# The order of the first reads and transfers on two DMA queues in a split-precision field-fusion kernel

### What does this kernel compute?

```python
x_not = jnp.take(field_vectors, not_idx, axis=1)              # two negated fields
t = jnp.tanh(jax.nn.relu(x_not @ Wn1 + bn1) @ Wn2 + bn2)
iv = field_vectors.at[:, not_idx, :].set(t)

def pair_fuse(pairs, W1, b1, W2, b2):
    v = jnp.concatenate([jnp.take(iv, pairs[:, 0], axis=1), jnp.take(iv, pairs[:, 1], axis=1)], axis=-1)
    return jax.nn.relu(v @ W1 + b1) @ W2 + b2
and_out = pair_fuse(and_pairs, Wa1, ba1, Wa2, ba2)
or_out = pair_fuse(or_pairs, Wo1, bo1, Wo2, bo2)
processed = jnp.zeros((num_fields,)).at[and_pairs.reshape(-1)].set(1.0).at[or_pairs.reshape(-1)].set(1.0)
remaining = 1.0 - processed
sum_res = and_out.sum(axis=1) + or_out.sum(axis=1) + jnp.einsum('bfh,f->bh', iv, remaining)
return sum_res / (and_pairs.shape[0] + or_pairs.shape[0] + remaining.sum())
```

### Which lines change?

On SP the read of the two negated fields' numbers and the lower half of the first columns now stand ahead of the lower half of the first weight block. On ACT the same read now stands ahead of the three index transfers; these are followed by the upper half of the first columns, and then the upper half of the first weights. All that is issued behind keeps its order.

```diff
@@ -336,10 +336,10 @@
-        load_block(sp, 0, 0, 0, LOWER)
         registers = Fields(sp)
         negated = registers.load(not_idx, 2)
         first_columns(sp, negated, 0, LOWER)
+        load_block(sp, 0, 0, 0, LOWER)
         load_block(sp, 0, 0, 1, LOWER)
         first_columns(sp, negated, 1, LOWER)
         for p in range(2):
@@ -524,12 +524,13 @@
     @block.scalar
     def _(act):
+
+        negated = Fields(act).load(not_idx, 2)
         for first, src in ((0, not_idx), (2, and_pairs.rearrange("(o a) b -> o (a b)", o=1)), (6, or_pairs)):
             n = src.shape[1]
             act.dma_start(idx_i[:, first:first + n], src.to_broadcast([P, n])).then_inc(idx_landed, DMA)
+        first_columns(act, negated, 0, UPPER)
         load_block(act, 0, 0, 0, UPPER)
-        negated = Fields(act).load(not_idx, 2)
-        first_columns(act, negated, 0, UPPER)
         load_block(act, 0, 0, 1, UPPER)
         first_columns(act, negated, 1, UPPER)
         member = []
```

### What did one profiled run look like?

The page is one execution under the profiler, slowest core; times in us unless marked ns, Lnnn a source line. Parts: engine busy times, 40 slices in busy tenths (PEclk is TensorE's granted clock), DMA queues, the critical chain, the costliest instruction groups (busy, mean ns, idle before and its releaser), DMA issues.

```text
span 503.9 us, 5950 instructions
## 1 busy us (share of the span) xinstructions
PE 494.1 (98%) x2134; PEld 401.8 (80%) x2134; DVE 370.4 (74%) x379; ACT 224.2 (45%) x265; POOL 73.9 (15%) x107
## 2 busy tenths in 40 slices
PE   8899999999999999999999999999999999999995
PEld 3687888888878888888888888888888888888884
DVE  4999989567689546666676769666887878886744
ACT  1344566655466635354454536423223274433430
POOL 6000001112000154994250000000000000000000
PEclk9899999999999999999999999999999999999998
DMA  7999028997521899896996327943242295223323
GB/s 160 297 222 201 1 49 187 268 240 119 142 82 42 199 222 207 121 151 104 188 228 168 93 76 146 190 117 92 83 115 94 85 220 156 84 99 110 116 52 83
DMA packets 73645, 70.69 MB, mean 140 GB/s; under 512 B 10592, under 2 KB 49552, under 8 KB 73616
## 3 DMA queue, kind: packets, MB, share of 16 engines
q1 hardware_dynamic: 62432, 55.07, 45.5%
q0 software_dynamic: 7680, 12.61, 15.1%
q10 hardware_dynamic: 3504, 2.63, 2.1%
HBM read 68.19 MB, written 2.10 MB: 139 GB/s over the span
## 4 chain that ended last, share of the span: by engine, by line
PE 87%; DVE 6%; DMA 3%; ACTq 1%; ACT 1%; issue 1%; DVEq 0%
PE acc L1012 87%; DMA w_raw<-in_L_rec_Wn 2%; DVE w_lo L712 1%; DMA tiles<-in_r_field_vectors 1%; DVE tiles L677 1%; DVE x_lo L720 1%; ACT x_hi L571 1%; DVE tiles L990 1%; DVE tiles L986 1%; DVE tiles L746 0%; ACTq L125 0%; DVE tiles L781 0%; ACTq L529 0%; ACT w_hi L563 0%; ACTq L287 0%
## 5 line engine op out<-in xcount | busy, mean ns | idle before, releaser
L1012 PE MATMUL acc<-x_hi,w_hi 128*128 128x512 f32 x704 | 274.3, 392 | 2.5 <-ACT x_hi L571 2.0
L1012 PE MATMUL acc<-x_lo,w_hi 128*128 128x512 f32 x704 | 274.4, 390 | 0.0
L1012 PE MATMUL acc<-x_hi,w_lo 128*128 128x512 f32 x704 | 274.2, 390 | 0.0
L1012 PEld LDWEIGHTS acc<-x_hi,w_hi 128*128 128x128 f32 x704 | 132.6, 188 | 33.1 <-issue 5.8
L1012 PEld LDWEIGHTS acc<-x_hi,w_lo 128*128 128x128 f32 x704 | 132.4, 188 | 27.8
L1012 PEld LDWEIGHTS acc<-x_lo,w_hi 128*128 128x128 f32 x704 | 132.5, 188 | 27.2
L720 DVE TENSOR_TENSOR x_lo<-tiles,x_hi 128x1024 fp32r<-128x1024 f32 x68 | 82.9, 1220 | 23.0 <-ACT x_hi L571 19.9
L571 ACT CAST x_hi<-tiles 128x1024 fp32r<-128x1024 f32 (+1 forms) x68 | 71.5, 1051 | 54.6 <-PE acc L1012 40.0
L565 ACT CAST w_hi<-w_raw 128x1024 fp32r<-128x1024 f32 x39 | 41.1, 1053 | 78.7 <-PE acc L1012 78.7
L715 DVE TENSOR_TENSOR w_lo<-w_raw,w_hi 128x1024 fp32r<-128x1024 f32 x39 | 47.6, 1220 | 37.4 <-ACT w_hi L565 37.4
L563 ACT CAST w_hi<-w_raw 128x512 fp32r<-128x512 f32 x48 | 27.4, 620 | 55.7 <-PE acc L1012 54.2
(11 more groups left out here) (68 smaller groups left out, 170.8 us busy)
## 6 DMA issues: line engine op xcount, KB each, us to landing
tiles<-in_r_field_vectors SPq DMA_DIRECT2D x44, 256.0 KB, 7.9
w_raw<-in_L_rec_Wo SPq DMA_DIRECT2D x64, 128.0 KB, 2.8
w_raw<-in_L_rec_Wa SPq DMA_DIRECT2D x60, 128.0 KB, 2.9
landing<-in_r_field_vectors SPq DMA_DIRECT2D x24, 256.0 KB, 5.7
w_raw<-in_L_rec_Wa POOLq DMA_DIRECT2D x48, 128.0 KB, 7.9
w_raw<-in_L_rec_Wa SPq DMA_DIRECT2D x8, 512.0 KB, 4.0
w_raw<-in_L_rec_Wo SPq DMA_DIRECT2D x8, 512.0 KB, 3.8
w_raw<-in_L_rec_Wn SPq DMA_DIRECT2D x6, 512.0 KB, 6.2
```

The lines of the kernel that those rows point to most:

```text
L1012: return nc.tensor.matmul(banks[:, b, :], w[:, b * P:(b + 1) * P], x_tile, start=start, stop=stop, skip_group_check=True)
```

### What were the times without the change?

| | |
|---|---|
| median of 3 runs | 505.37 us (505.11 to 507.16) |
| time of the profiled execution | 505.68 us |
| its span | 503.9 us |
| PE busy | 494.1 us (98%) |
| DVE busy | 370.4 us (74%) |
| ACT busy | 224.2 us (45%) |
| POOL busy | 73.9 us (15%) |
| first product matmul (L1012) starts | 15.19 us |

### Faster or slower?

The kernel now needs 0.7% more time.

| | before | changed |
|---|---|---|
| median, 6 runs each | 505.59 us | 509.46 us (508.81 to 510.49) |
| span of the profiled execution | 503.9 us | 507.8 us |
| last index transfer issued on ACT | 1.68 us | 3.90 us |
| VectorE has the indices | 5.16 us | 10.32 us |
| first transposes begin | 12.72 us | 16.07 us |

The changed kernel is slower: the ratio to the kernel before is 1.007, 95% interval 1.0057 to 1.0084, or 3.9 us.

A forecast was written before the change was run, and what follows sets the result against it. The prediction took TensorE, busy 98% of the span, to bound the kernel through its start. It added 1.1 us for later transposes and 0.2 for sharing and pause to 505.4, about 506.7 us, range 505.1 to 508.1.

The forecast's parts named there:

- The direction: Whole kernel: slower, about 506.7 us from 505.4; chance of slower by over 0.5% 0.08, within 0.5% 0.89.
- which wait would end last on VectorE: Before the first transposes: the order of the fields, done at 13.8 us, would hold them, 1.1 us later than 12.72.
- the earlier issue of the columns: At the kernel's start: ACT issues columns at about 4.95 us for 5.88, landing by about 11.8, a gain of 0.9 us.
- the time from the indices' issue to their landing: Index transfers on ACT: VectorE gets the indices 3.5 us after the last issue, as before, so at 7.95 us.
- a further fraction of a microsecond: Before the first product: index packets sharing DMA engines with SP's columns, and TensorE's longer pause, may add 0.2 us together.
- the register read: On ACT, ahead of the index transfers: takes 2.8 us, so the last one is issued at about 4.5 us for 1.68.
- the first weights: On ACT: issued by 6.8 us, landing near 12.8 and cast by 13.9, before x_hi needs ACT, so not binding.
- the start of TensorE as the measure: First product, 15.19 us before: TensorE is busy 98% of the span, so the change is worth its effect on that start.
- The extra cost that the prediction gave to TensorE's longer pause: Before the first product: the longer pause, with index packets sharing DMA engines, may add a further 0.2 us.

### Why was the prediction wrong?

- **The direction was right, the size was not.** Forecast were 1.3 us more (506.7 us, at most 508.1); measured were 3.9 more (509.46).
- **Right: which wait would end last on VectorE.** The step was that the index transfers, moved behind ACT's register read, delay VectorE's work on the order of the fields, so that the first transposes wait for it and the earlier issue of the columns is lost. That is what the trace shows: the transposes began at 16.07 us, right behind the last operation of that work, and no longer waited for columns, as they had for 1.71 us before.
- **Wrong: the time from the indices' issue to their landing.** It was carried over from the kernel before (3.5 us) with "a further fraction of a microsecond" for sharing the DMA engines with SP's columns. It was 6.4 us. This is the term that broke the sum: the first transposes were forecast 1.1 us later than before and came 3.35 us later, 2.9 us more for this way and 0.6 less for the read (below). In the kernel before, SP was busy reading registers while the indices moved, and until 5.2 us its queue had moved only 160 packets, the large ones of its weights (0.26 MB); in the changed kernel SP issues its columns at 3.03 us, 0.06 us after ACT's first index transfer. From 4.4 to 8.0 us SP's queue moved 715 packets with 0.36 MB and ACT's 261 packets with nearly no bytes. The Trainium skill, DMA: Bandwidth & Descriptors, section Queues, rings and completion order, says that each DMA engine goes round the queues with work, packet by packet; by that rule small index packets take turns with column packets. The trace agrees in part: the indices took 6.4 us for 3.4, but packets took only 41% of the 16 engines' time from 4.4 to 8.0 us, so the engines had room, and SP's queue moved hardly more packets in that stretch (724 for 715) when GpSimd issued the index transfers. Shown is that the way is long in this place and short in others; what held the index packets back, in the engines or ahead of them, stays open.
- **Partly right: the register read.** It was put at 2.8 us and took 2.2 (0.75 to 2.94 us), with nothing beside it, so the last index transfer was issued at 3.90 and not at 4.5. That made the error smaller, not larger. On SP the same read ended so early that its columns were issued at 3.03 us for 5.53 before, which is what put them beside the index transfers.
- **Wrong: the first weights.** They were to be issued on ACT by 6.8, to land near 12.8 us and to bind nothing. They were issued by 6.3, and ACT got them at 15.93, 9.6 us later. With four issues between the two casts (`w_hi` and `x_hi`) that branch ended 0.4 us behind the indices' own. They stood on ACT's queue behind the index packets and the columns. With the index transfers alone put back ahead of the read they still came at 13.74, and the kernel took 506.68 us, 1.0 over the kernel before.
- **Wrong in its reason: the start of TensorE as the measure.** The prediction took the time of the first product for what counts. That start moved by 3.7 us (15.19 to 18.93) and the kernel by 3.9, so the number alone would not show it. VectorE sets the pace here: it is busy 48.4 of the 50 us from 12 to 62 us in the kernel before (TensorE 47.8), and its delay of 3.35 us at the first transposes, with small waits behind it, is the 3.8 us by which it lags up to the second layer and the 3.65 us at the end. With 16 warm-up matmuls for 11 the clock stayed at 2.4 GHz, the products with low parts began 1.6 us sooner, and the kernel took 509.56 us for 509.46. The extra cost that the prediction gave to TensorE's longer pause did not show. TensorE still mattered where it held a buffer that the next split needed: with the index transfers issued by GpSimd, VectorE waited 1.1 us for that in the profiled execution.

**The main cause** of the 3.9 us is the place of the index transfers, behind the read on ACT's queue and beside SP's columns. It delays VectorE's work on the order of the fields (indices at 10.32 us for 5.16) and holds up the columns and weights issued behind them on the same queue. With only those three transfers put back ahead of the read the kernel took 506.68 us, 2.8 of the 3.9 us less, and with only their issue moved to GpSimd 506.08, ratio 1.0005 (0.9996 to 1.0015) to the kernel before. With the weights alone put back ahead of the columns it took 509.85: their place is not the cause as long as the indices are late. With index transfers and weights both put back and only the read moved ahead it took 507.42, 1.7 over the kernel before: the kernel before moves its first weights while the registers are read, and the change leaves the DMA engines idle in that time. How much of the 3.9 us this is cannot be read from that run, as SP's read took longer in it (its second load 2.6 us for 0.85 in the changed kernel) and so the engines were idle longer.

### What carries over to other kernels?

Before a small transfer is moved behind anything, follow who waits for it: here 4 KB of indices stood at the head of 5.8 us of VectorE work with only 1.7 us of room. The time from issue to landing of a small transfer is no constant; here the same 4 KB took 3.0 to 6.4 us by what stood beside them, so read what the other queues send in the new place. And a transfer that needs no register is what fills the time in which a register is read.

### What did the runs show of the hardware?

- Three index transfers of 1, 2 and 1 KB on ACT's queue: the last landed 3.0 us after its issue with nothing of SP's beside it, 3.4 beside SP's weights, 4.7 beside SP's weights with columns behind them, 6.4 beside SP's columns. On GpSimd's queue, with columns issued on both others, it was 4.1.
- The order of the transfers in front changes what lands behind: ACT's first columns landed a median 5.2 us after their issue in the kernel before, 5.4 with the indices first, 6.6 with the indices first and the weights ahead of the columns, 8.7 in the changed kernel, and 9.5 with the read first and the indices and weights ahead of them.
- A load of two field numbers from DRAM into registers (the second load of a read) took 0.83 to 0.92 us in the kernels that read first of all. On SP it took 2.26 to 2.60 us in the three kernels in which ACT issued the index transfers in the same time.
- A full-speed TensorE clock over the first products (1.00 for 0.50 of 2.4 GHz) showed no gain (509.56 us for 509.46), as VectorE set the pace of what followed.
